# Order and queues of the first loads in a conditioned transformer block: first qkv weight group ahead of the fourth modulation half, small loads on ScalarE's queue

## The edit

SyncE no longer issues x of batch element 0, the four scale inputs and the two rows of the qkv bias; ScalarE's queue issues them, right behind the exponential of the condition. On SyncE the first qkv weight group now stands in front of the fourth modulation half, the row of the fc2 bias behind it, and the wait for the zeroed bias rows moves to the projection bias, whose two rows are written out in place of the helper.

```diff
@@ @block.sync
-            def load_bias(i):
-                src, _, y_raw, _ = biases[i]
-                for row in (64, 96):
-                    sp.dma_start(y_raw[row:row + 1, :], src).then_inc(bias_in[i], 16)
...
-            load_ada(0, 1)
-            sp.dma_start(xin[:, :], x[0]).then_inc(x_in, 16)
-            load_ada(2)
-            for i, g in enumerate((g1, g2, qg, kg)):
-                sp.dma_start(gains[:, i:i + 1], g.partition_broadcast(P)).then_inc(gains_in, 16)
+            load_ada(0, 1, 2)
+            load_w(0)
+            load_ada(3)
             sp.dma_start(fc2_b_rows, fc2_b.partition_broadcast(B)).then_inc(fc2_b_in, 16)
-            sp.wait_ge(bias_zeroed, 2)
-            load_bias(0)
-            load_ada(3)
-            load_w(0)
             sp.wait_ge(x_scaled, 1)
             sp.dma_start(xin[:, :], x[1]).then_inc(x_in, 16)
             load_w(1)
...
             load_ada(8, 9)
-            load_bias(1)
+            sp.wait_ge(bias_zeroed, 2)
+            for row in (64, 96):
+                sp.dma_start(wp_y_raw[row:row + 1, :], proj_b).then_inc(bias_in[1], 16)
             load_w(5)
@@ @block.scalar
             nc.scalar.activation(sigm[:, 0, :, :], condt[:, :, :], ACT.Exp, scale=-1.0).then_inc(silu_exp, 1)
+            act.dma_start(xin[:, :], x[0]).then_inc(x_in, 16)
+            for i, gain in enumerate((g1, g2, qg, kg)):
+                act.dma_start(gains[:, i:i + 1], gain.partition_broadcast(P)).then_inc(gains_in, 16)
+            act.wait_ge(bias_zeroed, 2)
+            for row in (64, 96):
+                act.dma_start(wq_y_raw[row:row + 1, :], qkv_b).then_inc(bias_in[0], 16)
```

## The program it belongs to

```python
mod = silu(c) @ ada_w.T + ada_b                  # (32, 6*576)
shift_msa, scale_msa, gate_msa, shift_mlp, scale_mlp, gate_mlp = split(mod, 6)
gate_msa, gate_mlp = tanh(gate_msa), tanh(gate_mlp)
h = rmsnorm(x, g1) * (1 + scale_msa) + shift_msa
q, k, v = split_heads(h @ qkv_w.T + qkv_b)       # 16 heads of 36
q, k = rmsnorm(q, qg) * 36 ** -0.5, rmsnorm(k, kg)
o = softmax(q @ k.T) @ v
x = x + gate_msa * (o @ proj_w.T + proj_b)
h2 = rmsnorm(x, g2) * (1 + scale_mlp) + shift_mlp
x = x + gate_mlp * (gelu(h2 @ fc1_w.T + fc1_b) @ fc2_w.T + fc2_b)
```

## The kernel as it stood

| | |
|---|---|
| median of 3 runs | 1718.3 us (1718.25 to 1724.57) |
| profiled execution, own time | 1723.9 us |
| its span | 1722.1 us |
| granted TensorE clock, mean | 0.993 |
| PE busy | 1686.9 us (98%) |
| VectorE, ScalarE, GpSimd busy | 66%, 56%, 29% |
| chain that ended last | PE 93%, DMA 2%, DVE 1%, ACT 1%, SPq 1%, issue 1% |
| HBM read, written | 157.97 MB, 85.16 MB |

### Profiler output for the unedited kernel

How to read it: one execution, slowest core, us unless ns; L and a number is a source line. 1 busy time by engine, 2 the same in 40 slices (tenths; PEclk the granted TensorE clock), 3 DMA queues, 4 the chain that set the end, 5 groups by cost and what they waited for, 6 DMA issues and landing times.

```text
span 1722.1 us, 35575 instructions
## 1 busy us (share of the span) xinstructions
PE 1686.9 (98%) x11672; PEld 1539.0 (89%) x11672; DVE 1140.4 (66%) x2724; ACT 958.2 (56%) x2165; POOL 505.9 (29%) x740
## 2 busy tenths in 40 slices
PE   6999999999999999999999999999999999999998
PEld 3699999999999999988998888888888999999998
DVE  4788888888888888887732434432346766766676
ACT  4677777777777777776754444443434333333332
POOL 1355555655556555555001121112000000000000
PEclk8999999999999999999999999999999999999999
DMA  9511111110111111112646766767356676666665
GB/s 253 152 42 42 41 55 55 55 55 27 55 55 55 55 35 47 56 60 69 208 144 235 243 228 231 244 229 239 137 194 206 209 224 203 207 218 206 201 218 179
DMA packets 111443, 244.04 MB, mean 142 GB/s; under 512 B 12160, under 2 KB 27276, under 8 KB 111376
## 3 DMA queue, kind: packets, MB, share of 16 engines
q1 hardware_dynamic: 111376, 243.17, 44.0%
HBM read 157.97 MB, written 85.16 MB: 141 GB/s over the span
## 4 chain that ended last, share of the span: by engine, by line
PE 93%; DMA 2%; DVE 1%; ACT 1%; SPq 1%; issue 1%; DVEq 0%; ACTq 0%
PE acc L1567 27%; PE acc L1780 22%; PE q_ps L661 20%; PE y_ps L722 7%; PE pt_ps L691 3%; PE ts_ps L681 3%; PE ts_ps L673 2%; PE tk_ps L673 2%; PE o_ps L697 1%; PE y_ps L599 1%; PE y_ps L641 1%; DMA ada<-ada_b_dram 1%; PE y_ps L709 1%; PE acc L1718 1%; PE o_ps L699 1%
## 5 line engine op out<-in xcount | busy, mean ns | idle before, releaser
L1303 POOL TENSOR_TENSOR rpow<-ssg,minus_half 128x8 f32<-128x8 f32 x128 | 222.1, 1735 | 322.5 <-DVE ssg L1200 322.5
L1780 PE MATMUL acc<-w_hi,a_hi 128*128 128x288 f32 x987 | 293.4, 297 | 4.0 <-DVE a_lo L1916 3.8
L1780 PE MATMUL acc<-w_lo,a_hi 128*128 128x288 f32 x987 | 290.4, 294 | 0.0
L1780 PE MATMUL acc<-w_hi,a_lo 128*128 128x288 f32 x987 | 290.1, 294 | 0.0
L1832 ACT ACTIVATE a_hi<-a_lo_raw 128x896 fp32r<-128x896 f32 x144 | 137.1, 952 | 217.0 <-PE acc L1780 216.2
L1589 ACT ACTIVATE g<-acc,fc_b 128x512 f32<-128x512 f32 (+1 forms) x162 | 102.0, 639 | 236.5 <-PE acc L1567 230.6
L897 ACT ACTIVATE pr<-ts_ps,neg_max 128x128 f32<-128x128 f32 x512 | 145.9, 368 | 97.3 <-DVE neg_max L1151 97.0
L1780 PEld LDWEIGHTS acc<-w_hi,a_hi 128*128 128x128 f32 x987 | 185.5, 188 | 7.6 <-issue 4.4
L1780 PEld LDWEIGHTS acc<-w_lo,a_hi 128*128 128x128 f32 x987 | 185.8, 188 | 0.0
L1780 PEld LDWEIGHTS acc<-w_hi,a_lo 128*128 128x128 f32 x987 | 185.7, 188 | 0.0
L1599 DVE TENSOR_TENSOR g<-g 128x256 f32<-128x256 f32 (+1 forms) x81 | 31.9, 394 | 223.2 <-ACT g L1589 223.2
(11 more groups left out here) (202 smaller groups left out, 3852.8 us busy)
## 6 DMA issues: line engine op xcount, KB each, us to landing
a_lo_raw<-gelu_sums SPq DMA_DIRECT2D x144, 384.0 KB, 3.3
gelu_sums<-g SPq DMA_DIRECT2D x63, 768.0 KB, 4.0
xin<-x_dram SPq DMA_DIRECT2D x32, 288.0 KB, 2.9
xres<-x_dram SPq DMA_DIRECT2D x32, 288.0 KB, 3.2
gate<-gate_msa_rows SPq DMA_DIRECT2D x32, 288.0 KB, 4.0
x_after_attention<-x SPq DMA_DIRECT2D x32, 288.0 KB, 2.1
row<-x_after_attention SPq DMA_DIRECT2D x32, 288.0 KB, 4.3
bias<-gated_fc_bias_rows SPq DMA_DIRECT2D x32, 288.0 KB, 4.7
```

Source lines behind the costliest of these rows:

```text
L1303: nc.gpsimd.tensor_tensor(rpow[:, :], ssg[:, :], minus_half[:, :], ALU.pow).then_inc(qk_pow, 1)
L1780: ins = nc.tensor.matmul(acc[:, bank, 0:NH], a[:, s, :], w[:, s, :], start=(k == 0 and j == 0), stop=(k == MP - 1 and j == 2))
```

## Forecast, written ahead of the run

The prediction took the DMA engines to bound the first 50 us, then the wait for the seventh modulation half and PE behind it; 0.4 to 1.2 us saved should survive, giving 1717.5 us, range 1715.0 to 1720.5.

## Timing with the edit

Change in run time: +0.17%.

| | before | changed |
|---|---|---|
| median of 19 runs | 1720.08 us (1718.25 to 1724.78) | 1723.72 us (1722.75 to 1726.43) |
| ratio to before, 95% interval | | 1.0017 [1.0010, 1.0024] |
| profiled execution: own time, span | 1723.9, 1722.1 us | 1723.98, 1722.2 us |
| granted TensorE clock, mean | 0.993 | 0.994 |

The change makes the kernel slower by 0.17%, which is 2.9 us (0.0017 x 1720). The two profiled executions have the same span, because the one of before was a long one: its own time is 3.8 us above its median, and that of the changed kernel only 0.3 us. So the spans don't show the difference; the first 80 us and the experiments do.

The account below looks back on a forecast made before the run.

Parts of the forecast that it names:

- the dip: DMA slices from 10 to 14 us at 199 and 200 GB/s, against 250 to 350 nearly everywhere else from 4 us.
- The 1.7 us taken off for the dip: Fourth half's landing: about 1.7 us of queue no longer empty or occupied by small transfers, subtracted from the 4.2 us delay.
- its own two slices: 10 to 14 us: two slices, each some 85 GB/s low, 0.34 MB, at 285 GB/s 1.2 us for the seventh half.
- The strongest other way: Start-up: fourth half held back 4.2 us to 20.4 us, first qkv matmul at 29.2 us, later halves follow; time 1719.2 us.

## Afterwards

### Why the prediction was wrong

The prediction was 1717.5 us, between 1715.0 and 1720.5 us; measured were 1723.72 us, and 2.9 us slower by the ratio where 0.4 to 1.2 us faster was forecast.

The main cause of the outcome: the fourth modulation half, which the modulation of x and with it the first qkv matmul need, is ready at 24.2 us instead of 16.3 us. Of these 7.9 us, 3.8 us come from the four loads of the scale inputs, 512 packets of 4 bytes, which pass while the half and the first qkv weight group are queued: with these loads left out of the changed kernel the half is ready at 20.4 us, and the loss is gone (0.9992 [0.9979, 1.0005]). The other 4.1 us remain then; they are close to the 4.2 us that the 1,188 KB of the weight group, now in front of the half, take at 285 GB/s, though the kernel before, against which they count, still has its small loads. With the first qkv matmul at 34.6 us PE comes to the seventh half's matmuls at 47.1 us, 3.1 to 3.5 us past the 43.9 and 43.5 us at which that half was there in two executions of the code of before. This lateness is the loss, 2.9 us by the ratio.

- That the DMA engines set the pace in the first 50 us held before, but not the way it was used. There the chain of waits ran through the landing of the seventh half, and PE sat idle 2.0 to 2.5 us ahead of it. These were the slack of the path over the fourth half. The change used it up and more.
- The step that failed is that a large transfer would fill the dip, the 10 to 14 us in which "SyncE's queue has nothing large to issue". With the order alone changed the weight group was issued there, at 9.85 us, and the rate from 10 to 14 us was not higher but lower (81 and 57 GB/s, against 199 and 200 in one execution of the code of before and 89 and 181 in another). With the scale loads left out as well the same stretch ran at 272 and 353 GB/s. The packets of before already pointed there; the first line of the DMA view of the kernel before, 10 to 12 us:

```profile
DMA packets 834, 0.40 MB, mean 199 GB/s; under 512 B 519, under 2 KB 809, under 8 KB 834
```

  519 of the 834 packets in the low slice are under 512 bytes. In the slice before it, 28 of 522 were, at 349 GB/s. In the second low slice, 12 to 14 us, only 109 of 439 are, so the count explains the first half of the dip better than the second. The prediction named small transfers only as an aside, and then counted the whole dip as a gain.
- The fourth half was to land near 18.8 us (16.3 plus 4.2 less 1.7), and was there at 24.2 us: the 4.2 us for the bytes was about right (4.1 us were left without the scale loads, 3.4 us with everything on one queue). The 1.7 us taken off for the dip, for which the prediction gave no working (its own two slices were worth 1.2 us), was wrong in sign: the small loads added 3.8 us. They moved to another queue and 3 us forward, where they met the second and third half; from 8 to 12 us the engines moved 124 and 162 GB/s, and the issue of the weight group's two tail transfers took 2.92 us.
- The first qkv matmul was to start 8.7 us behind the landing (6.0 us to the end of the modulation, 2.6 us of splitting): it took 10.4 us. The half's ten matmuls took 4.30 us instead of 2.61 us: PE had been idle for 4.37 us when they began, and the granted clock of the slices from 24 to 28 us was 0.62 and 0.52, so mostly the lower of its two levels, 1.2 GHz. The prediction carried over a duration measured at 2.4 GHz. The group, which was to land near 18 us, was rounded from 21.5 us instead of 22.2 us, hardly earlier, and its split then stood behind the modulation anyway.
- That PE carries the chain behind the seventh half, so that the difference survives to the end, was right: behind the start-up, from `neg_max` near 80 us, the changed kernel takes 1641.3 us, and the kernel before, with three matmuls added near 70 us, 1641.1 us. The profiled execution of before took 1642.6 us there, so single traces can be off by more than a microsecond.
- The strongest other way, that the half is held back and PE with it, was the right one, too small. It had the half 4.2 us late and priced it at 0.9 us; the half was 7.9 us late. Its end was another, too: no later half was waited for, PE itself was late.
- The level was off as well. The prediction stood on 1718.3 us, the median of three runs; 19 runs of before gave 1720.08 us. 1.8 us of the 6.2 us between 1717.5 and 1723.72 us come from there.

The order alone, with all loads left on SyncE's queue, made the kernel 1.0009 [1.0001, 1.0018] times as long; the loads on ScalarE's queue alone 1.0005 [0.9995, 1.0014], which can't be told from nothing; with both and without the scale loads it was 0.9992 [0.9979, 1.0005]. With the order alone and no scale loads it was 0.9999 [0.9988, 1.0011]. So the order puts the fourth half on the path, and the small packets in front of it are what makes that cost time at the end. For the changed kernel with and without the scale loads the intervals are apart ([1.0010, 1.0024] and [0.9979, 1.0005]); for the order alone they overlap, and the traces show its part more sharply than the times. Leaving the loads out also frees VectorE of a wait, so that x of the next batch element is issued 4 to 5 us earlier, but behind the half. The kernel before without the scale loads was not run: whether the order would cost something against it is open.

The Trainium skill, page "DMA: Bandwidth & Descriptors", section "Issuing engines are not separate DMA queues", says that transfers started by different engines run on the same 16 DMA engines and interleave, and that starting them from several engines saves only the time of initiating them. The trace agrees: with the scale loads left out of both, the engines moved 302 GB/s from 4 to 22 us with two queues and 316 GB/s with one (means of nine slices).

### What to carry to other kernels

Before a queue's dip is filled with a large transfer, look at what passes in it: count the small packets of that slice, and test the dip by leaving them out. A transfer moved ahead of another delays the one behind, here by 3.4 to 4.1 us where its bytes at 285 GB/s are 4.2 us, so find the slack of that one first, here the 2.0 to 2.5 us that PE waited further on. And where an effect of some microseconds is sought, look at more than one execution: the same 20 matmuls took 6.70 us in one trace and 5.01 us in the other, and mainly for that the trace of before was 2.2 us late at the end of the start-up.

### What the runs showed of the hardware

Four loads of 0.5 KB each, 128 packets of 4 bytes, cost far more than their bytes. In the six kernels that have them, two neighbouring slices of 2 us between 8 and 14 us moved only 57 to 208 GB/s each; in the two without them no slice was under 250 GB/s from 4 to 22 us. The loads took 6.2 to 10.0 us from issue to landing on ScalarE's queue, and 4.6 to 7.3 us on SyncE's, among the large ones. The Trainium skill, page "DMA: Bandwidth & Descriptors", section "Specifications", gives 512 bytes as the least transfer for the full rate and says that below it the engine reads, modifies and writes; the first agrees with the slices here (349 GB/s with 28 of 522 packets under 512 bytes, 199 GB/s with 519 of 834), the second no run here shows. Why the engines move so little for some microseconds after the small packets, although larger ones have been issued, is not settled: in the kernel with only the order changed the rate of the finest slices was 0 from 11.0 to 13.0 us, with the 864 KB transfer issued at 9.85 us. The DMA view of that kernel, 10 to 14 us in 40 slices of 0.1 us:

```profile
GB/s 369 324 300 232 186 71 70 47 24 1 0 0 0 0 0 0 0 0 0 0 0 0 0 0 0 0 0 0 0 0 0 1 71 139 168 110 121 208 127 196
DMA packets 722, 0.28 MB, mean 69 GB/s; under 512 B 527, under 2 KB 706, under 8 KB 722
```

The granted clock differed between executions of the same code. In the profiled execution of before it was 0.64 and 0.50 from 44 to 48 us, after a wait of 1.99 us; in the kernel that is the same up to 68 us it stayed 1.00 there, after a wait of 2.51 us. So two executions of one kernel differ by 1.7 us on the same 20 matmuls.
